# Running maxima of edge logits on 128 partitions instead of 16, with a regrouped node phase

### What is the reference?

```python
xn = _layernorm(x)
feat_src = (feat @ W_n).reshape(N, H, D)                 # feat = xn
el = jnp.einsum('nhd,hdt->nht', feat_src, attn_l)        # source terms
er = jnp.einsum('nhd,hdt->nht', feat_src, attn_r)        # destination terms
em = jnp.einsum('ef,hft->eht', e_pro, attn_m)
e = (einsum('eht,et->eh', el[src], mask) + einsum('eht,et->eh', er[dst], mask) + einsum('eht,et->eh', em, mask)) / 3.0
e = jnp.where(e > 0, e, NEG_SLOPE * e)
e_max = jax.ops.segment_max(e, dst, num_segments=N)
e_exp = jnp.exp(e - e_max[dst])
e_sum = jax.ops.segment_sum(e_exp, dst, num_segments=N)
rst = jax.ops.segment_sum(feat_src[src] * (e_exp / e_sum[dst])[:, :, None], dst, num_segments=N)
# mix: q softmax over features, k softmax over nodes, context = k^T v, out = context q, Wout, layer norm
x = x + rst + mix(xn)
x = x + ffn(_layernorm(x))
```

### What was edited?

- The logits of a step go through one transpose to 128 partitions (two visits, 8 heads, 8 chunks) by 128 edges, where they went through eight to 16 partitions by 1,024. The two scans run over 128 edges. Runs that cross chunks are joined: VectorE turns the blocks with the two end columns by its own 32x32 transposes, scans 31 columns each way, turns the result, and adds it with a penalty to every chunk in two operations. One transpose by TensorE brings the maxima back, where eight did.
- The penalties become a table of 448 numbers for each chunk, made in the node phase from a new input, stored to HBM, and loaded for each visit as 64 rows of 896 bytes (before: 8 rows of 2,050 bytes).
- The node table is stored two tiles at a time.
- The 32 columns of destination terms are projected together with the values of the linear attention, no longer with the table's rows.
- 27 groups are gathered ahead, where 26 were.

```diff
@@ -42,10 +42,16 @@
 K = V // 2
+JHC = 2 * H * C
+Q = 32
+TB = 3 * P + 2 * Q
+TP = P
+TR = 2 * C
+TN = TR * P
 SLOTS = 4
...
 NEAR = 8
-PRE = 26
+PRE = 27
 EARLY = 18
...
@@ -53,6 +59,7 @@
 BEFORE = 3
+TPAIRS = -(-NT // 2)
 NEG = -1.0e30
...
@@ -311,15 +317,14 @@
                 load_x(c)
-            for dst, name in ((d_lin, "dst_lin"), (dp_lin, "dst_prev_lin")):
-                sp.dma_start(dst[:, :], io[name].rearrange("(p n) -> p n", p=P)).then_inc(dst_in, 16)
+            sp.dma_start(d_ext[:, :], io["dst_ext"]).then_inc(dst_in, 16)
             first = io["group_first"]
...
             load_x(2)
-            sp.dma_start(wqkv[:, :, :], io["Wqkv"].rearrange("(c p) n -> p c n", p=P)).then_inc(late_in, 16)
+            sp.dma_start(wqkv[:, :, 0:3 * D], io["Wqkv"].rearrange("(c p) n -> p c n", p=P)).then_inc(late_in, 16)
             load_xT(3)
...
@@ -330,10 +335,9 @@
             sp.wait_ge(derived, 1)
-            sp.dma_start(scr["dst16"].rearrange("(p n) -> p n", p=P), d16[:, :]).then_inc(stored, 16)
+            sp.dma_start(scr["dst16"].rearrange("(p n) -> p n", p=TP), d16[:, :]).then_inc(stored, 16)
             sp.wait_ge(derived, 2)
-            sp.dma_start(scr["pen"][0:EP].rearrange("(p n) -> p n", p=P), pen[:, :]).then_inc(stored, 16)
-            sp.dma_start(scr["pen"][EP:EP + 1].rearrange("(p n) -> p n", p=1), pen[0:1, 0:1]).then_inc(stored, 16)
+            sp.dma_start(scr["tabs"].rearrange("(p g) c n -> p (g c) n", g=2), tabs[:, :, :]).then_inc(stored, 16)
             sp.wait_ge(visits_ok, 1)
...
@@ -399,17 +403,20 @@
-            def store_table(t, s):
-                pool.wait_ge(trow_ok, t * 2 + 1)
-                if t >= XB:
-                    pool.wait_ge(table_out[t % XB], 16 * (t // XB))
-                pool.dma_start(scr["table"][t], trow[:, t % XR, :]).then_inc(table_out[t % XB], 16)
-            tiles(pool, (store_table, 0), unrolled=True)
+            def store_table(n):
+                t, m = 2 * n, min(2, NT - 2 * n)
+                pool.wait_ge(trow_ok, t + m)
+                if n >= XB:
+                    pool.wait_ge(table_out[n % XB], 16 * (n // XB))
+                pool.dma_start(scr["table"][t:t + m].rearrange("a p c -> p a c"), trow[:, t % XR:t % XR + m, :]) \
+                    .then_inc(table_out[n % XB], 16)
+            for n in range(TPAIRS):
+                store_table(n)
             pool.wait_ge(late_in, 16 * 4)
             for i in range(XB):
-                pool.wait_ge(table_out[i], 16 * len(range(i, NT, XB)))
+                pool.wait_ge(table_out[i], 16 * len(range(i, TPAIRS, XB)))
...
@@ -429,6 +436,8 @@
                 act.copy(wcat[:, k, D:D + 2 * HT], ps_ft[k][:, 0:2 * HT]).then_inc(attn_wc, 1)
+            act.wait_ge(attn_wc, KD)
+            act.copy(wqkv[:, :, 3 * D:3 * D + HT], wcat[:, :, ROW:ROW + HT]).then_inc(attn_wc, 1)
             act.wait_ge(made, UNIT)
...
@@ -440,9 +449,9 @@
-                    act.wait_ge(table_out[t % XB], 16 * ((t - XR) // XB + 1))
+                    n = (t - XR) // 2
+                    act.wait_ge(table_out[n % XB], 16 * (n // XB + 1))
                 act.mul(trow[:, t % XR, :], ps_row[t % 4][:, 0:ROW], rstd_x[:, t:t + 1]).then_inc(trow_ok, 1)
-                act.mul(er_f[:, t, :], ps_row[t % 4][:, ROW:ROW + HT], rstd_x[:, t:t + 1]).then_inc(trow_ok, 1)
...
@@ -457,6 +466,7 @@
                         rstd_x[:, row_of(t)]).then_inc(kept, 1)
+                act.mul(flat(er_f, t), ps_v[s][:, D:ROW], rstd_x[:, row_of(t)]).then_inc(kept, 1)
...
@@ -509,11 +519,11 @@
                 dve.wait_ge(mean_ps, 3)
-                dve.tensor_tensor(wqkv[:, k, 2 * D:3 * D], wqkv[:, k, 2 * D:3 * D], ps_v[0][:, 0:D],
+                dve.tensor_tensor(wqkv[:, k, 2 * D:3 * D + HT], wqkv[:, k, 2 * D:3 * D + HT], ps_v[0][:, 0:ROW],
                                   ALU.subtract).then_inc(centered, 1)
             def edge_tables():
-                dve.wait_ge(dst_in, 16 * 5)
+                dve.wait_ge(dst_in, 16 * 4)
                 dve.wait_ge(made, UNIT)
...
@@ -530,15 +540,43 @@
+            own = d_ext[:, 1:TN + 1].rearrange("p (r n) -> p r n", n=P)
+            NEXT, BACK, CUM, START, CUMB = 3 * P, 3 * P + Q, slice(0, P), slice(P, 2 * P), slice(2 * P, 3 * P)
             def short_dst():
-                dve.tensor_copy(d16[:, :], d_lin[:, :]).then_inc(derived, 1)
+                dve.tensor_copy(d16[:, :], d_ext[:, 1:TN + 1]).then_inc(derived, 1)
             def run_starts():
-                dve.tensor_tensor(starts[:, :], d_lin[:, :], dp_lin[:, :], ALU.not_equal).then_inc(step, 1)
+                dve.tensor_tensor(tabs[:, :, START], own, d_ext[:, 0:TN].rearrange("p (r n) -> p r n", n=P),
+                                  ALU.not_equal).then_inc(tabled, 1)
+            def apart_before():
+                dve.tensor_tensor(tabs[:, :, CUM], own, d_ext[:, 0:TN:P].unsqueeze(2).broadcast_to([TP, TR, P]),
+                                  ALU.not_equal).then_inc(tabled, 1)
+                dve.wait_ge(tabled, 2)
+                dve.memset(tabs[:, 0:TR:C, CUM], 1.0).then_inc(tabled, 1)
+            def apart_after():
+                dve.tensor_tensor(tabs[:, :, CUMB], own, d_ext[:, P + 1:TN + 2:P].unsqueeze(2).broadcast_to([TP, TR, P]),
+                                  ALU.not_equal).then_inc(tabled, 1)
+                dve.wait_ge(tabled, 4)
+                dve.memset(tabs[:, C - 1:TR:C, CUMB], 1.0).then_inc(tabled, 1)
+            def chunk_rows():
+                dve.wait_ge(tabled, 5)
+                for g in range(2):
+                    rows = slice(g * C, g * C + C)
+                    for to, of in ((NEXT, P - 1), (BACK, 2 * P)):
+                        dve.tensor_copy(tabs[:, rows, to:to + Q].rearrange("p c (a n) -> p c a n", n=C),
+                                        tabs[:, rows, of].unsqueeze(1).unsqueeze(1).broadcast_to([TP, C, Q // C, C])) \
+                            .then_inc(tabled, 1)
             def penalties():
-                dve.wait_ge(step, 8)
-                dve.tensor_scalar(pen[:, :], starts[:, :], NEG, None, ALU.mult).then_inc(derived, 1)
+                dve.wait_ge(tabled, 9)
+                dve.tensor_scalar(tabs[:, :, :], tabs[:, :, :], NEG, None, ALU.mult).then_inc(derived, 1)
...
@@ -587,9 +626,9 @@
             dve.memset(ctx_sb[:, :, :], 0.0).then_inc(ctx_c, 1)
-            dve.wait_ge(trow_ok, 2 * NT)
+            dve.wait_ge(kept, 4 * NT)
             for i in range(XB):
-                dve.wait_ge(table_out[i], 16 * len(range(i, NT, XB)))
+                dve.wait_ge(table_out[i], 16 * len(range(i, TPAIRS, XB)))
...
@@ -687,9 +726,9 @@
-                    pe.wait_ge(trow_ok, (t - 3) * 2)
+                    pe.wait_ge(trow_ok, t - 3)
                 for k in range(KD):
-                    last = pe.matmul(ps_row[t % 4][:, 0:D + 2 * HT], part(xq, t, k), wcat[:, k, :],
+                    last = pe.matmul(ps_row[t % 4][:, 0:ROW], part(xq, t, k), wcat[:, k, 0:ROW],
                                      start=(k == 0), stop=(k == KD - 1))
...
@@ -703,10 +742,11 @@
                 pe.wait_ge(late_in, 16 * 4)
+                pe.wait_ge(attn_wc, KD + 1)
                 for k in range(KD):
...
                 for k in range(KD):
-                    last = pe.matmul(ps_v[0][:, 0:D], cen[:, :], wqkv[:, k, 2 * D:3 * D],
+                    last = pe.matmul(ps_v[0][:, 0:ROW], cen[:, :], wqkv[:, k, 2 * D:3 * D + HT],
                                      start=(k == 0), stop=(k == KD - 1))
...
@@ -716,20 +756,19 @@
-                    pe.wait_ge(kept, (t - 1) * 3)
+                    pe.wait_ge(kept, (t - 1) * 4)
                 elif t == 1:
-                    pe.wait_ge(trow_ok, 2 * NT)
+                    pe.wait_ge(trow_ok, NT)
                 settle(pe)
...
                 for k in range(KD):
-                    last = pe.matmul(ps_v[s][:, 0:D], part(xq, t, k), wqkv[:, k, 2 * D:3 * D],
+                    last = pe.matmul(ps_v[s][:, 0:ROW], part(xq, t, k), wqkv[:, k, 2 * D:3 * D + HT],
                                      start=(k == 0), stop=(k == KD - 1))
...
             tiles(pe, (project_qkv, 0), unrolled=True)
-            pe.wait_ge(kept, 3 * NT)
-            pe.wait_ge(trow_ok, 2 * NT)
+            pe.wait_ge(kept, 4 * NT)
...
@@ -794,7 +833,7 @@
         d16r = sb("d16r", [P, SLOTS, 2, GE], U16)
-        penr = sb("penr", [2 * H, SLOTS, GE + 1], BF16)
+        tabr = sb("tabr", [JHC, SLOTS, TB], BF16)
         er3 = sb("er3e", [P, SLOTS, 2, 3 * HT], BF16)
...
@@ -813,7 +855,7 @@
         ps_z = ps("ps_z", [P, 2 * C * HT])
-        ps_e = ps("ps_e", [P, 1024])
+        ps_e = ps("ps_e", [JHC, 4, P])
         ps_m = ps("ps_m", [P, 512])
...
@@ -884,8 +927,8 @@
                              .broadcast_to([P, GE])).then_inc(in_[s], 16)
-                sp.dma_start(penr[H * j:H * j + H, s, :], scr["pen"][row_of(g * GE, GE + 1)].rearrange("(a n) -> a n", a=1)
-                             .broadcast_to([H, GE + 1])).then_inc(in_[s], 16)
```

(94 more changed lines are left out.)

3 lines of the change are left out of this document (1 added, 2 removed).

### Where does the old version spend its time?

One profiled execution on the slowest core, in us unless ns is written; L12 is line 12 of the kernel. 1 busy time (PEld: TensorE's weight loads), 2 busy tenths in 40 slices (PEclk: granted clock), 3 DMA queues, 4 the chain that ended last, 5 costly groups with the idle time before them and its releaser, 6 DMA issues. The chain is left out here.

```text
span 3126.0 us, 74943 instructions
## 1 busy us (share of the span) xinstructions
PE 2864.9 (92%) x21342; PEld 2372.5 (76%) x21343; DVE 2634.9 (84%) x4799; ACT 1699.5 (54%) x5754; POOL 1614.5 (52%) x1721
## 2 busy tenths in 40 slices
PE   8996599998999999999999999999499999999999
PEld 6565477777777777777777777777388888888899
DVE  5676699998999998899999999999687777777776
ACT  6552256665666666666666666666443333333343
POOL 3777677777777777777777777775000000000000
PEclk9998799999999999999999999999699999999999
DMA  8678867776677767676767767775210000000000
GB/s 317 214 252 301 308 199 209 201 207 197 203 217 208 204 206 199 199 211 200 210 200 200 209 200 216 205 209 151 85 55 22 21 22 21 22 21 18 18 23 11
DMA packets 275739, 499.69 MB, mean 160 GB/s; under 512 B 80615, under 2 KB 177410, under 8 KB 268816
## 3 DMA queue, kind: packets, MB, share of 16 engines
q0 software_dynamic: 85264, 282.10, 31.1%
q1 hardware_dynamic: 190336, 215.88, 21.5%
HBM read 410.22 MB, written 87.57 MB: 159 GB/s over the span
## 5 line engine op out<-in xcount | busy, mean ns | idle before, releaser
L946 POOL DMA_INDIRECT gat<-scratch_table,idx x1356 | 1307.3, 964 | 419.1 <-issue 409.1
L1344 PE MATMUL ps_s<-msg,oh 128*128 128x272 f32 x3992 | 1023.6, 405 | 105.9 <-ACT tmp L1015 56.0
L1344 PEld LDWEIGHTS ps_s<-msg,oh 128*128 128x128 f32 x3992 | 738.5, 192 | 253.8 <-ACT tmp L1015 106.7
L1024 ACT ACTIVATE acc<-acc,sc 128x33 f32<-128x33 f32 x2000 | 458.8, 340 | 221.0 <-DVE acc L1138 219.3
L1635 ACT ACTIVATE h<-ps_h,fsh,fsc 128x512 f32<-128x512 f32 (+1 forms) x416 | 291.1, 751 | 507.8 <-PE ps_h L1849 507.8
L1151 DVE TENSOR_TENSOR msg<-gat,ps_m 128x2048 f32<-128x2048 f32 x250 | 558.7, 2276 | 0.5 <-ACT ps_m L1030 0.5
L1588 POOL DMA_DIRECT2D out<-y x13 | 9.9, 758 | 896.7 <-DVE y L1803 896.7
L1015 ACT ACTIVATE tmp<-ps_s,sc 128x33 f32<-128x33 f32 x2000 | 386.7, 305 | 17.2
L1004 ACT CAST oh<-ps_o 128x1024 f32<-128x1024 bf16 x250 | 259.3, 1037 | 141.5 <-PE ps_o L1281 131.4
L1678 DVE CAST h_hi<-h 128x1024 fp32r<-128x1024 f32 (+1 forms) x208 | 137.3, 660 | 200.7 <-ACT h L1635 200.5
L1164 DVE TENSOR_TENSOR_SCAN runm<-penr,ps_e 16x1024 f32<-16x1024 bf16 x125 | 284.3, 2274 | 12.8
(11 more groups left out here) (222 smaller groups left out, 5133.0 us busy)
## 6 DMA issues: line engine op xcount, KB each, us to landing
d16r<-scratch_dst SPq DMA_DIRECT2D x250, 256.0 KB
scratch_acc<-acc SPq DMA_DIRECT2D x250, 136.0 KB
scratch_ahead<-stage SPq DMA_DIRECT2D x26, 1152.0 KB, 5.1
gat<-scratch_ahead POOLq DMA_DIRECT2D x26, 1152.0 KB
edge<-in_edge SPq DMA_DIRECT2D x250, 88.0 KB
gat<-scratch_table,idx POOLq DMA_INDIRECT x1356
scratch_table<-stage POOLq DMA_DIRECT2D x49, 144.0 KB, 5.2
xq<-in_xT SPq DMA_DIRECT2D x7, 896.0 KB, 10.5
```

Source lines behind the costliest of these rows:

```text
L946: pool.indirect_dma_start(out=gat[:, s, c, :], out_offset=None, in_=scr["table_rows"], in_offset=bass.IndirectOffsetOnAxis(ap=rows[:, at:a ...
L1024: act.mul(acc[:, new, cols], acc[:, old, cols], sc[:, j, 0, h:h + 1]).then_inc(scaled, 1)
L1344: last = pe.matmul(ps_s[j][:, 0:SUMS], oh[:, s, j, c, :], msg[:, 2 * (s % 2) + j, c, :], start=(c == 0), stop=(c == n - 1), skip_group_che ...
```

### How fast was the old version?

| | |
|---|---|
| median of 3 runs (lowest to highest) | 3124.01 us (3116.37 to 3127.91) |
| profiled execution, its own time | 3127.9 us |
| profiled execution, span | 3126.0 us, mean granted TensorE clock 0.974 of full speed |
| busy share of the span | TensorE 92%, VectorE 84%, ScalarE 54%, GpSimd 52% |
| node phase / edge phase / feed-forward phase | to about 364 us / to about 2213 us / to the end |
| edge phase, 500 to 2000 us, VectorE busy | 1418.3 of 1500 us |
| edge phase, 500 to 2000 us, TensorE busy | 1386.1 of 1500 us |
| edge phase, 500 to 2000 us, GpSimd busy | 1138.2 of 1500 us |
| the scan forward (L1159) and the scan back (L1164), whole kernel | 284.4 us and 284.3 us, 125 of each |

### Did it help?

The kernel needs nearly the same time, 0.41% more.

The changed kernel takes 3139.16 us (median of 5 runs, 3137.74 to 3142.80); the kernel before 3124.78 us beside it. The ratio is 1.0041, 95% interval 1.0025 to 1.0056: slower, by about 13 us by the ratio and 14.4 by the medians.

What follows compares the result with a forecast made beforehand. GpSimd's back-to-back gathers, not VectorE, were taken to pace the edge phase. Group ahead -9.6, tail -4, small waits -3 and node phase +1 sum to about -16 us: 3108 us, range 3086 to 3126.

Steps and rivals of the forecast that it cites:

- GpSimd paces the edge phase, and a faster VectorE can't bring a row sooner: Edge phase: GpSimd's gathers come back to back, one every 1.273 us, waiting only 1.8 us of 1500 for VectorE.
- The new maxima free about 2.3 us of VectorE a step: Edge phase: nine operations take about 2.2 us against 4.55 for two scans, giving VectorE some 290 us in all.
- Nearly all of it becomes waiting for GpSimd: Edge phase: time freed on VectorE and TensorE, which loses fourteen transposes a step, mostly turns into waiting for GpSimd.
- One more group ahead takes 9.6 us from the edge phase's gathers: Edge phase: 8 fewer gathers at 1.273 us save 10.2 us, less 0.6 us for the group's load: -9.6.
- The tail shrinks by 4 us: From last gather to next phase, 43.4 us: last two steps, one or two pairs of scans on the path: -4.
- Fewer small waits, 3 us: Edge phase: fewer small waits, put at -3 us in the sum.
- The node phase lengthens by 1 us: Node phase: extra group costs 10.6 us behind a table that ends earlier; ScalarE work moves to attention's projections; net +1.
- the narrower projections: Node phase: the table's matmuls have 288 columns for 320, a tenth of some 60 us, so the table ends earlier.
- The way to a slower kernel: Penalty tables delay the node table, moved ScalarE work the attention; edge phase gives only 10 back: 3142 us; slower 0.07.
- the moved ScalarE work: Node phase: ScalarE's 0.284 us a tile moves to the attention's projections; in the slower case 49 x 0.284 = 14 us.

### Why was the prediction wrong?

It forecast 3108 us, 16 less than before, from 3086 to 3126. The changed kernel takes 3139 us, 0.41% more than the kernel before (0.25 to 0.56%). The main cause is the table of penalties that the new maxima need, and most of it is the making: 11.9 us of work on VectorE for 3.8, laid in the node phase between the row norms that the node table waits for. Without three of its four parts (the chunk parts, which join runs across chunks) the kernel takes 3129.3 us, 9.9 less by the medians (0.21% less by the ratios to the kernel before), and the node phase is 10.1 us shorter. The rest of the cause is the loading: when, in the kernel without the chunk parts and with 26 groups ahead, only a quarter of the table's rows was loaded, it took 0.16% less, about 5 us.

Two steps of the sum failed, and they share the miss. The node phase was put at +1 us and gained 17.0. The edge phase was to get 16.6 us shorter (9.6 by the group gathered ahead, 4 in the tail, 3 in small waits) and got 3.1 shorter.

- **GpSimd paces the edge phase, and a faster VectorE can't bring a row sooner: right.** The gathers kept their pace, 1,167 in 1500 us for 1,168 before, while VectorE gave up 213 us of work there and TensorE 114. With 169 gathers taken out the kernel before ran 46 us faster, at 3077 (one run). A gather lasts 0.96 us on GpSimd and the next one begins 0.30 us later. The Trainium skill (Perfetto Trace Analysis, section "DMA Instruction — SWDGE (GPSIMD)") says that such an instruction ends in the profile when its descriptors are written, not when the data has moved; the trace agrees, as a gather of the groups ahead is busy for 1.00 us on GpSimd and its rows land 3.7 us (median) behind its issue.
- **The new maxima free about 2.3 us of VectorE a step: nearly right, 2.0.** The nine operations take 2.65 us, estimated at 2.2; the scans over 128 columns took 418 and 428 ns, not 350. "Nearly all of it becomes waiting for GpSimd" was right for the measured kernel, but it isn't the whole story. With one gather in eight left out of both kernels, so that GpSimd no longer paces them, the mean step fell from 14.12 us with the long scans to 13.85 with the new maxima, and no further. A ring from VectorE's differences of the maxima through ScalarE's scaling (or VectorE's messages), TensorE's segment sums and source terms to VectorE's logits takes 13.5 us, as the waits of such a step read, and the scans are not in it.
- **One more group ahead takes 9.6 us from the edge phase's gathers: right in the number (9.1), by luck.** Two terms that it didn't have cancelled. With 26 groups in the changed kernel the gathers took 14.2 us more, so the group is worth 14 to them; why 14 and not 10 is open. The loads of the larger penalty table took some of it back: with 26 groups and three parts of the table not made, the gathers took 1813.9 us, and with a quarter of the penalty rows loaded 1806.3. The prediction had no term for these loads. The Trainium skill (Trainium Kernel Development and Optimization, section "Key Constraints") says that transfers issued from SyncE's, ScalarE's and GpSimd's queues share the same 16 DMA engines and interleave. The trace agrees: loads on SyncE's queue went from 16 to 56 KB a visit, and GpSimd's waits for its own rows fell from 17.9 us to 7.0 when a quarter of those rows was loaded.
- **The tail shrinks by 4 us: wrong, it grew by 6.0.** With 26 groups ahead it was 43.9 us, about as before: the 27th group lets the gathers end earlier than the last steps can follow. TensorE's last wait for rows came 61 us ahead of the end of the gathers, so that from there the steps went at their own pace, 13.2 to 13.6 us in three of the last five; with 26 groups it came 12.5 us ahead. With the penalty loads cut as well the tail was 40.8, 2.6 less than before. That the shorter maxima save this is not shown: an untouched phase differs by more between two profiles.
- **Fewer small waits, 3 us: wrong.** From 500 to 2000 us GpSimd's waits for rows to land went from 4.7 to 9.3 us, and its waits for VectorE, only 1.8 us before, to 1.2.
- **The node phase lengthens by 1 us: wrong, 17.0. This is the larger of the two steps that failed.** The sum counted 10.6 us for the extra group and the narrower projections, some 6 us, as a gain for the table, which leaves 4.6 and not 1, and it took the penalty table's operations for free. They were on the path. VectorE, ScalarE and TensorE go through the tiles in lockstep with four buffers of slack; three operations of 2.27 us and more of 1.4 and 2.0 came between norms of 0.7 us a tile. TensorE was busy 22.7 of the 30 us from 30 to 60 us, and its granted clock fell to 0.89; without the chunk parts it was busy 29.2, at 1.00. The projections ended 6.6 us later than before instead of 6 earlier; without the chunk parts they ended 2.4 us earlier. Both chains that end the phase moved: the attention by 9.2 us, and by -0.5 without the chunk parts; the gathers ahead by 20.4. Before, the attention ended the phase: the next one began 5.7 us behind it (5.7 in the changed kernel with 26 groups, too) and 13.6 us behind the last gather ahead. In the changed kernel the gathers end it, and 10.1 us pass behind the last one, so before they had only some 3 us to spare (an estimate from these two). With 26 groups the phase was 8.4 us shorter. Undoing both brought it back to 363.4 us, where 363.9 was before.
- **The way to a slower kernel was named, at 3142 us:** tables on VectorE that hold up the node table, the moved ScalarE work, and an edge phase that gives only 10 back. The time came close to it, at 3139, in part by luck. The tables were the cause, but the moved ScalarE work, priced at 14 us, shows no cost (without the chunk parts the attention ended as before), and the edge phase gave back 3.1.

The account, in ratios to the kernel before, at 26 groups ahead, where the changed kernel stood at 1.0050 (1.0033 to 1.0066): without the chunk parts of the table 1.0025 (1.0015 to 1.0034); with only a quarter of the penalty rows loaded as well 1.0009 (1.0000 to 1.0018). So the table work is 0.25% or 8 us, the loads 0.16% or 5 us, both rough, as these intervals meet at their ends. What is left, the new maxima themselves, the paired stores and the moved projection, brings no gain that shows. The 27th group moves the time by no more than the intervals allow to tell (1.0041 for 1.0050). Which of the last three costs or gives a microsecond or two wasn't tried apart.

### What carries over to other kernels?

Where another engine paces a phase, work taken from the busiest one is worth only the gap between the two, and behind that stands the next ring of waits; look for the ring that the work isn't in before giving it a price. Preparation that a faster step needs has to be priced where it is made and where it is loaded: here 7.8 us more work on VectorE, in lockstep with two other engines, ended the projections 9.0 us later, while its busy time hardly grew (25.5 of the 30 us from 30 to 60 us, for 23.8 in the kernel before). When two chains end a phase, price each change against both, and measure the slack of the one that isn't last.

### What did the runs show of the hardware?

- A scan over 1,024 columns on 16 partitions took 2275 ns (2.2 ns a column), one over 128 columns on 128 partitions 418 to 428, one over 31 columns about 200 (195 and 222). An estimate by columns alone, 280 ns for 128, is short by some 140.
- TensorE's granted clock fell in more steps once TensorE had less to do: it was below 0.95 in 8 of 124 steps of the edge phase before and in 26 after, and the latter took 15 us and more, but for one, where most free steps took 13.5 to 13.9. In 28 of the 32 steps of 15 us and more of the changed kernel TensorE waited for rows in the step or the one before it (0.6 to 5.4 us); right behind such a wait the source terms took 2.07 us, where a free step shows 1.03. With one gather in eight left out, where TensorE waited for no rows, it was 1 step before and 8 after. So less work on an engine that is nearly full can bring its slower level, 1.2 GHz, with it.
- Behind the new maxima VectorE stands idle for 1.3 us a step on average (135.1 us in 103 steps, shown as "issue"); by the program it reads two slot numbers into registers there. Before, with the same reads behind the second long scan, it was 0.21 us (21.8 us in 103 steps). That the reads take the time, and that the long scan covered them, is read from the program and wasn't tried.
